# Expert tiles of at most 64 rows in two column groups of TensorE, in a perceiver block with a mixture of 64 experts

### Which function is being tuned?

```python
E = 64; K = 8; C = 512; I = 256; H = 512
scores = jax.nn.sigmoid(x @ gate_w.T)
topw, topi = jax.lax.top_k(scores, K)
topw = topw / topw.sum(-1, keepdims=True)
...
g = jax.nn.silu(jnp.einsum('ech,eih->eci', buf, expert_wg))
u = jnp.einsum('ech,eih->eci', buf, expert_wu)
out_buf = jnp.einsum('eci,ehi->ech', g * u, expert_wd)
rows = out_buf[e_flat, pos]
routed = (rows.reshape(T, K, h) * topw[..., None]).sum(1)
return (shared + routed).reshape(b, s, h)
```

### Which lines change?

A tile that holds at most 64 rows is worked in another way; all others stay as they were.

- Its turned rows are copied in float32 for 64 columns (xtf), in place of the low part.
- Gate and up: for each of four chunks of the contraction, two float32 matmuls of 64 stationary columns and 256 moving columns, one into the lower and one into the upper 64 partitions, instead of three fp32r matmuls of 128 stationary and 512 moving columns. The halves hold different hidden units of the same rows.
- Down: two float32 matmuls of 64 stationary and 256 moving columns for each of two chunks, instead of one of 128 and 512. Partitions 0 to 63 get the left half of each output row, the others the right half.
- The scatter-add writes 128 half rows (1 KB) instead of 128 rows (2 KB), by a second table of slots with numbers of half rows.
- The kind of a tile is in the item table; TensorE, VectorE and GpSimd branch on it.
- Weight splits and gathers are done for all items as before. SyncE's load of the gate and up weights into a buffer also waits for the gate and up product that reads it.
- Ahead of the items there are two more loads of the table, about ten small VectorE operations and one larger.

```diff
-                V.tensor_tensor(tile.xtl[item.par][:, :, :], xt_ps[tile.half][:, :].rearrange("p (c n) -> p c n", c=DC),
-                                tile.xth[item.par][:, :, :].bitcast(F32), ALU.subtract).then_inc(tile.s["xT_low"], 1)
...
+                turned = xt_ps[tile.half][:, :].rearrange("p (c n) -> p c n", c=DC)
+                dve.sem_inc(tick, 1)
+                with dve.If(item.kind(tile.half) < (2 if tile.half else TABLE + 1)):
+                    V.tensor_tensor(tile.xtl[item.par][:, :, :], turned, tile.xth[item.par][:, :, :].bitcast(F32), ALU.subtract).then_inc(tile.s["xT_low"], 1)
+                with dve.Else():
+                    V.tensor_copy(tile.xtf[item.par][:, :, :], turned[:, :, 0:HALF]).then_inc(tile.s["xT_low"], 1)
...
-                        w_done(sp, "gu_low", its[k])
-                        sp.sem_inc(tick, 1)
+                        before(sp, "gu", its[k + 1])
                         load_gu(k % NW, es[k - part + 1])
...
-                nc.gpsimd.indirect_dma_start(sums[item.par], bass.IndirectOffsetOnAxis(ia[item.q][:, tile.half:tile.half + 1], 0), tile.ys[item.q][:, :], None,
-                                             compute_op=ALU.add).then_inc(s_added[item.par], 16)
+                rows = bass.IndirectOffsetOnAxis(ia[item.q][:, tile.half:tile.half + 1], 0)
+                with pool.If(item.kind(tile.half) < 2):
+                    nc.gpsimd.indirect_dma_start(sums[item.par], rows, tile.ys[item.q][:, :], None,
+                                                 compute_op=ALU.add).then_inc(s_added[item.par], 16)
+                with pool.Else():
+                    nc.gpsimd.indirect_dma_start(half_rows[item.par], rows, tile.ys[item.q][:, 0:D // 2], None,
+                                                 compute_op=ALU.add).then_inc(s_added[item.par], 16)
...
-                for c in range(DC):
-                    last = split_mm(gu_ps[tile.half][:, :], tile.xth[item.par], tile.xtl[item.par], guh[item.par], gul[item.par], c, DC)
-                last.then_inc(tile.s["gu"], 1)
+                with pe.If(item.kind(tile.half) < 2):
+                    for c in range(DC):
+                        last = split_mm(gu_ps[tile.half][:, :], tile.xth[item.par], tile.xtl[item.par], guh[item.par], gul[item.par], c, DC)
+                    last.then_inc(tile.s["gu"], 1)
+                with pe.Else():
+                    for c in range(DC):
+                        for a in range(2):
+                            out = gu_ps[tile.half][a * HALF:(a + 1) * HALF, :].rearrange("p (g n) -> p g n", g=2)[:, :, 0:P]
+                            w = wgu[item.w][:, c, :].rearrange("p (g a n) -> p g a n", g=2, a=2)[:, :, a, :]
+                            last = mm(out, tile.xtf[item.par][:, c, :], w, start=c == 0, stop=c == DC - 1)
+                    last.then_inc(tile.s["gu"], 1)
...
-                for c in range(IC):
-                    last = mm(y_ps[tile.half][:, :], tile.ht[:, c, :], wd[item.w][:, c, :], start=c == 0, stop=c == IC - 1)
-                last.then_inc(tile.s["down"], 1)
+                with pe.If(item.kind(tile.half) < 2):
+                    for c in range(IC):
+                        last = mm(y_ps[tile.half][:, :], tile.ht[:, c, :], wd[item.w][:, c, :], start=c == 0, stop=c == IC - 1)
+                    last.then_inc(tile.s["down"], 1)
+                with pe.Else():
+                    for c in range(IC):
+                        for a in range(2):
+                            last = mm(y_ps[tile.half][a * HALF:(a + 1) * HALF, 0:D // 2], tile.ht[:, 0, c * HALF:(c + 1) * HALF],
+                                      wd[item.w][:, c, a * (D // 2):(a + 1) * (D // 2)], start=c == 0, stop=c == IC - 1)
+                    last.then_inc(tile.s["down"], 1)
```

More of the change, by code:

```diff
@@ L1192 @@
 NR = 2 * JB
+HALF = P // 2
+TABLE = NR * E
 class Tile:
@@ L1209, in __init__ @@
         self.xtl = [sb(f"xtl{i}_", [P, DC, P], F32R) for i in range(2)]
+        self.xtf = [sb(f"xtf{i}_", [P, DC, HALF]) for i in range(2)]
         self.ht = sb("ht_", [P, IC, P])
@@ L1235, in stage_b @@
         wgu, wd = ([sb(f"w{n}{i}", [P, a, D]) for i in range(NW - 1)] + [last] for n, a, last in (("gu", DC, d.sgu_in), ("d", IC, d.sdn_in)))
-        guh, gul = ([sb(f"gu{n}{i}", [P, DC, 2 * I], F32R) for i in range(2)] for n in "hl")
+        guh = [sb(f"guh{i}", [P, DC, 2 * I], F32R) for i in range(2)]
         igs = sb("ig", [P, U, 2], I32)
@@ L1240, in stage_b @@
         warm = sb("warm", [1, 1])
-        tg = sb("slots_in", [P, NR, E, 2])
-        src, dst = sb("src_rows", [P, NR, E], I32), sb("dst_rows", [P, NR, E], I32)
+        tg = sb("slots_in", [P, 2, NR, E, 2])
+        src, dst = sb("src_rows", [P, NR, E], I32), sb("dst_rows", [P, 2, NR, E], I32)
+        upper = sb("upper", [P, 1])
         end, col = d.end, d.col
@@ L1247, in stage_b @@
         sgu_ps, sd_ps = (bank[2], bank[3], bank[4], bank[5]), y_ps
-        row, run = sb("row", [1, 7, P]), sb("run", [1, 3, P])
+        row, run = sb("row", [1, 12, P]), sb("run", [1, 3, P])
         half = sb("parity", [1, 2])
@@ L1251, in stage_b @@
         etab = sb("etab", [1, P + 3], I32)
+        gul = [sb(f"gul{i}", [P, DC, 2 * I], F32R) for i in range(2)]
         TAB2, TAB3 = 4 * (P + 1), 8 * (P + 1)
@@ L1259, in stage_b @@
         sums = (d.acc, d.acc1)
+        half_rows = [a.rearrange("t (h n) -> (t h) n", h=2) for a in sums]
         s_wgu = [sem(f"wgu_in{i}") for i in range(NW)]
         s_wd = [sem(f"wd_in{i}") for i in range(NW)]
-        s_go, s_gone = sem("scatter_begun"), sem("gather_begun")
+        s_go = sem("scatter_begun")
         s_w = {n: sem(n) for n in ("gu_high", "gu_low")}
@@ L1267, in stage_b @@
         s_slots = [sem(f"slots_in{i}") for i in range(2)]
+        s_twice = sem("slots_of_small_tiles_in")
         s_last = sem("last_slot_in")
@@ L1286, in col, with kind @@
             def col(self, half):
-                return nc.s_assert_within(self.more + half * E, 0, NR * E - 1, skip_runtime_bounds_check_because="only used where the item is valid")
+                return nc.s_assert_within(self.more if half else self.valid - 1, 0, 2 * TABLE - 1, skip_runtime_bounds_check_because="only used where the item is valid")
+            def kind(self, half):
+                return self.two if half else self.valid
             def nth(self, half):
@@ L1292, in load @@
         def load(eng, where):
-            _, v = nc.values_load_multi_w_load_instructions(where, engines=[eng.engine], min_val=0, max_val=NR * E,
+            _, v = nc.values_load_multi_w_load_instructions(where, engines=[eng.engine], min_val=0, max_val=2 * TABLE,
                                                             skip_runtime_bounds_check_because=BOUNDED)
@@ L1355, in _ @@
             for j, r in enumerate((slice(0, 2), slice(2, NR))):
-                sp.dma_start(tg[:, r, :, :], d.table.rearrange("(r p) e w -> p r e w", p=P)[:, r, :, :]).then_inc(s_slots[j], 16)
+                sp.dma_start(tg[:, 0, r, :, :], d.table.rearrange("(r p) e w -> p r e w", p=P)[:, r, :, :]).then_inc(s_slots[j], 16)
+            for j in range(2):
+                sp.dma_start(tg[j * HALF:(j + 1) * HALF, 1, :, :, :], d.table.rearrange("(r p) e w -> p r e w", p=P)[0:HALF, :, :, :]).then_inc(s_twice, 16)
             sp.wait_ge(d.s_picked, 1)
@@ L1476, in weigh @@
                 nc.scalar.activation(tile.ys[item.q][:, :], y_ps[tile.half][:, :], ACT.Copy,
-                                     scale=tg[:, :, :, :].rearrange("p r e w -> p (r e) w")[:, bass.ds(item.col(tile.half), 1), 1]).then_inc(tile.s["y_ready"], 1)
+                                     scale=tg[:, :, :, :, :].rearrange("p v r e w -> p (v r e) w")[:, bass.ds(item.col(tile.half), 1), 1]).then_inc(tile.s["y_ready"], 1)
             def shared_xt(j):
@@ L1526, in _ @@
             act.wait_ge(s_slots[1], 16)
+            act.wait_ge(s_twice, 32)
             act.wait_ge(s_ss, 16 * SHB)
@@ L1557, in low_x @@
                 done(dve, tile, "xT_high", item)
-                V.tensor_tensor(tile.xtl[item.par][:, :, :], xt_ps[tile.half][:, :].rearrange("p (c n) -> p c n", c=DC),
-                                tile.xth[item.par][:, :, :].bitcast(F32), ALU.subtract).then_inc(tile.s["xT_low"], 1)
-            def columns(table, item):
-                first = nc.s_assert_within(item.more, 0, (NR - 1) * E - 1, skip_runtime_bounds_check_because="only used where the item is valid")
-                return table[:, :, :].rearrange("p r e -> p (r e)")[:, bass.ds(first, 2, E)]
+                turned = xt_ps[tile.half][:, :].rearrange("p (c n) -> p c n", c=DC)
[4 more added lines that the diff above has]
+                    V.tensor_copy(tile.xtf[item.par][:, :, :], turned[:, :, 0:HALF]).then_inc(tile.s["xT_low"], 1)
             def gather_rows(item):
-                V.tensor_copy(ig[item.q][:, :], columns(src, item)).then_inc(s_ig, 1)
```

(42 more changed lines are left out.)

### Where does the old version spend its time?

The page is one execution under the profiler, slowest core; times in us unless marked ns, Lnnn a source line. Parts: engine busy times, 40 slices in busy tenths (PEclk is TensorE's granted clock), DMA queues, the critical chain, the costliest instruction groups (busy, mean ns, idle before and its releaser), DMA issues. The chain is left out here.

```text
span 1294.3 us, 31761 instructions
## 1 busy us (share of the span) xinstructions
PE 1232.1 (95%) x9834; PEld 926.6 (72%) x9835; DVE 735.1 (57%) x1513; ACT 593.2 (46%) x1184; POOL 394.9 (31%) x312
## 2 busy tenths in 40 slices
PE   7999999999999999999999789999999999999993
PEld 5888787887877877877785447666677676667661
DVE  5354765756746657466556656656555555655550
ACT  2443443333434434344342165666655656656551
POOL 0001021030120110300203243457554755656442
PEclk8999999999999999999999999999999999999996
DMA  7632200210101102101012176999999999999886
GB/s 235 274 126 35 69 19 19 69 36 30 58 19 54 34 19 69 36 20 59 10 51 67 66 264 221 325 322 334 310 300 282 318 322 329 356 271 322 262 233 105
DMA packets 67657, 205.44 MB, mean 159 GB/s; under 512 B 16095, under 2 KB 18527, under 8 KB 57456
## 3 DMA queue, kind: packets, MB, share of 16 engines
q1 hardware_dynamic: 43680, 159.78, 34.2%
q0 software_dynamic: 23888, 44.40, 16.2%
HBM read 177.32 MB, written 37.03 MB: 166 GB/s over the span
## 5 line engine op out<-in xcount | busy, mean ns | idle before, releaser
L462 POOL TENSOR_TENSOR rstd<-vep,half 128x1 f32<-128x1 f32 x32 | 20.7, 647 | 555.9 <-DVE vep L639 555.9
L992 PE MATMUL bank<-ch,wkh 128*128 128x256 f32 x512 | 158.0, 309 | 4.8 <-DVE prob L764 2.5
L564 ACT ACTIVATE kt<-bank,colb 128x256 f32<-128x256 f32 x128 | 60.5, 473 | 222.3 <-PE bank L994 222.3
L1678 PE MATMUL ebank<-guh,xth 128*128 128x512 f32 x380 | 154.7, 407 | 1.4 <-DVE xtl L1558 0.8
L1553 DVE TENSOR_TENSOR gul<-wgu,guh 128x2048 fp32r<-128x2048 f32 x54 | 123.9, 2294 | 55.6 <-ACT guh L1469 47.8
L1397 POOL DMA_INDIRECT xg<-xn_rows,ig x95 | 122.8, 1293 | 86.2 <-issue 61.1
L1680 PE MATMUL ebank<-guh,xtl 128*128 128x512 f32 x380 | 149.1, 392 | 0.0
L1679 PE MATMUL ebank<-gul,xth 128*128 128x512 f32 x380 | 148.3, 390 | 0.0
L994 PE MATMUL bank<-ch,wkl 128*128 128x256 f32 x512 | 145.5, 284 | 0.0
L993 PE MATMUL bank<-cl,wkh 128*128 128x256 f32 x512 | 145.4, 284 | 0.0
L1708 PE MATMUL ebank<-wd,ht 128*128 128x512 f32 x292 | 134.3, 593 | 0.8 <-ACT ht L1454 0.8
(11 more groups left out here) (248 smaller groups left out, 2465.6 us busy)
## 6 DMA issues: line engine op xcount, KB each, us to landing
wgu<-in_egu SPq DMA_DIRECT2D x54, 1024.0 KB
wd<-in_edn SPq DMA_DIRECT2D x54, 512.0 KB
sgu<-in_egu SPq DMA_DIRECT2D x17, 1024.0 KB
craw<-in_ctx SPq DMA_DIRECT2D x32, 514.0 KB, 3.3
sdn<-in_edn SPq DMA_DIRECT2D x17, 512.0 KB
wqkv<-in_wqkv SPq DMA_DIRECT2D x1, 3072.0 KB, 18.4
second_sums<-x1b SPq DMA_DIRECT2D x9, 256.0 KB, 4.5
xa<-in_x SPq DMA_DIRECT2D x8, 256.0 KB, 2.7
```

The source lines that it names most:

```text
L992: mm(out, wkh[:, c, w], h[:, c, :], start=c == 0, stop=False)
L1678: mm(out, ah[:, c, :], bh[:, c, :], start=c == 0, stop=False)
```

### How long did it take before?

| | us |
|---|---|
| time, median of 3 runs (lowest, highest) | 1283.13 (1280.06, 1289.49) |
| span of the profiled execution | 1294.3 |

### Did it help?

New time over old: 1.0579, so slower.

| | before | after |
|---|---|---|
| time, median, us | 1282.03 | 1356.68 |
| lowest, highest, us | 1280.06, 1289.49 | 1353.59, 1358.89 |
| span of the profiled execution, us | 1294.3 | 1357.1 |

The change made the kernel slower by 74.7 us: ratio 1.0579, 95% interval 1.0557 to 1.0600. The profiled execution of before reached the experts' loop some 14 us later than every later profile did (778.0 us against 762 to 765), so the loops are compared with each other, not the spans.

The account below looks back on a forecast made before the run. It took TensorE, almost always busy, as the chain's main engine, with the DMA close behind. From 1283 us it took 19 for small tiles beside a second tile and 13 for single ones, and added 2 for setup: 1253 us, range 1228 to 1277.

Parts of the forecast that it names:

- The number of small tiles: Experts' loop: of 95 tiles, 31 are full and 64 are partial; about 32 of them were taken as small.
- two column groups run side by side: Small tiles on TensorE: overlapping groups make gate and up 1.7 us, down 0.86, gaining 1.9 us a tile, 61 for 32.
- the slower outcome that I had named: Small tiles on TensorE: column groups do not overlap, 3.4 + 1.7 us instead of 4.5, about 1305 us; chance of slower 0.08.
- the DMA takes back a large part of the gain: Experts' loop: weights land only just in time, so the 61 us gain shrinks to about 19 + 13 us.
- small tiles that are alone in their item: Single-tile items: 3.4 us of TensorE against 4.2 us for 1.5 MB of weights; 22 keep about 0.6 us each, 13 us.
- the sentence that named only two candidates for the pace: Experts' loop: the change lightens TensorE a lot and the DMA a little, so one of these two sets the pace.
- 2 us for setup: Setup for the change: claimed to add about 2 us to the kernel's time.

### Why was the prediction wrong?

The prediction was 1253 us, faster, with a range of 1228 to 1277 us. The kernel took 1356.68 us against 1282.03 us, 74.7 us slower.

**The main cause: the loop's code no longer stays on the engines.** The branch with its second set of matmuls nearly doubled TensorE's code in the loop from 1042 to 1954 instructions. In each turn of eight items it is then fetched again, in packets of 16 KB on an instruction queue that was silent from 840 us on in the kernel before. The kernel before with nothing added but this code on TensorE, behind a branch that is never taken, took 1353.06 us, 72 us over its 1280.61 us. VectorE's loop, grown from 310 to 438 instructions, does harm of the same size by itself: with TensorE's loop cut to 1506 instructions and no 16 KB fetch left, the kernel still took 1344.74 us, and taking 48 instructions out of VectorE's loop as well gave 1275.35 us. In the changed kernel both happen in the same turns, so the two prices of about 70 us hide behind each other and do not add up. No run lengthened a loop without a branch or kept the branches and shortened it, so length and number of branches are told apart by argument only: in the kernel of 1275.35 us TensorE still branched on every first tile, and no queue carried instructions from 840 to 1260 us; and where TensorE's loop was long, its long waits came once a turn, not once a branch.

**How the fetch turns into time.** First, idle time: 57 us of TensorE in eight waits of 4.7 to 9.0 us, one at the start of each turn of eight items, in which the profile shows nothing that TensorE waited for. Second, the clock: behind such a gap the granted clock was 0.50, which is 1.2 GHz, for 4.4 us in the stretch shown, and the next stretch had 1.00 again. In the kernel with the unused code the same matmuls were busy for 507.8 us instead of 487.9, and TensorE was idle for 59 us of the experts' loop instead of 5, so the clock is worth 20 us and idle time 54 us. Third, the end: the loop has 13 turns, items fill nine, and with VectorE's refetch the four empty ones outlast the merge of the two sums; with TensorE's refetch alone they do not. With nine turns the changed kernel took 1336.40 us, 20 us less. The price is then roughly 72 + 20 - 18 = 74 us, where 18 us is what the 29 small tiles give even so (the changed kernel took 1374.82 us with no tile marked as small).

The Trainium skill, in "Runtime: NRT & Kernel Launch", section "Instruction fetch mechanics", gives TensorE room for 2048 instructions and most other engines for 512, and says that a taken branch whose target is outside the current two pages (of 256 instructions each) forces a fetch before the engine goes on. The traces agree that TensorE has more room than VectorE (a loop of 1506 instructions ran without a fetch on the one, 438 were fetched again on the other), and that a fetch at the start of a turn stops the engine. For two pages as the limit of a jump the measurement on TensorE differs: loops of 1042 and 1506 instructions jumped back without one fetch from 840 to 1260 us. VectorE's loops of 310 and 390, which ran without one too, are shorter than two pages. The rooms taken as limits of a loop do not hold here either, since 1954 and 438 are below them and were fetched again. The packets of the second instruction queue were of 8 KB, not 16.

**The number of small tiles, and their matmuls: right.** I had taken 32 small tiles and there were 29. That two column groups run side by side, read from the attention's 32-column matmuls, held: a small tile's gate and up products took 1.88 us (I had said 1.7), its down product 1.01 us (0.86). That is 1.6 us a tile less than a full one, where I had said 1.9. So the slower outcome that I had named, groups that do not overlap, did not happen; the time went to the slower side in another way.

**That the DMA takes back a large part of the gain: in the main wrong.** With code short enough to stay, and 21 of the small tiles, the kernel took 1276.05 us, only 4.7 us under the kernel before, though by the lengths of single products TensorE's matmuls were 33 us shorter. I had let small tiles that are alone in their item keep 0.6 us of 1.9 each because of late weights; the prediction does not work that 0.6 us out. Halving the loads of gate and up weights raised the gain only to 9.4 us. The weights thus account for some 5 us of the loss. The trace shows where most of it lies: counted from the start of one matmul to the start of the next, TensorE spent 27 us less on the expert products but 22 us more on turning x and h, nearly all of it between a turning and what follows it. What holds TensorE there stays open.

**The failing step.** It is the sentence that named only two candidates for the pace, TensorE's work and the DMA's. The sum had 2 us for setup and nothing for the program itself; what stood in that place was a refetch of the loop that costs 72 us by TensorE's code alone; the changed program with no small tile was 94 us slower. The diff shows where it comes from: 8 + 4 matmuls in float32 for each tile, written out for 2 tiles and 8 items (912 / 16 = 57 instructions for each on TensorE), in a loop that ran without fetching. That last part could be read before: in the kernel before, the instruction queues moved nothing from 840 to 1260 us.

### What carries over to other kernels?

Before a branch goes into a loop that is written out many times, count the instructions of the loop on each engine, and look whether the instruction queues are silent while it runs: silence means that the loop is held and that this is worth keeping. Code behind a branch that is never taken is not free; here it cost 72 us of 1281. When "issue" (the profile shows nothing that the engine waited for) stands ahead of the first matmul of a turn and an instruction queue has packets there, shorten the loop on that engine first, then look at the next engine, since one refetch can hide another.

### What did the runs show of the hardware?

- TensorE's loop of 1506 instructions ran without fetches, and 1954 were fetched again in every turn, 58 to 66 packets of 16 KB in the experts' stage. VectorE's loop of 390 was held and that of 438 was fetched again, in packets of 8 KB. ScalarE's 410 and GpSimd's 444 were held. No run tried other lengths or moved a loop within the program, so these are cases and not limits.
- The refetch of 1 MB in all, 1% of the DMA engines' time, left TensorE idle for 53 to 57 us in eight long waits, one a turn. At each of them two packets of 16 KB started close together and took 0.9 to 2.1 us each, and TensorE went on 4.0 to 6.1 us after the later one had landed. So the packets' own time is the smaller part of the wait. What fills the rest is not shown, nor how much of it the busy DMA queues cause, since no run emptied them.
- After each of these waits TensorE worked at a granted clock of 0.50, for 3.0 to 6.6 us.
- Two matmul streams of 64 stationary columns in float32 ran at the same time: 16 records in 1.88 us, with 256 moving columns each. One after another they would take an estimated 3.4 us (16 halves of the 0.43 us that a record of 512 moving columns takes in the full down product, 1.72 us for four).
